# Five staging places for weights, four row buffers and a reordered VectorE list in a graph layer with a routed FFN

### Which function is being tuned?

```python
def _L0_gnn_ref(x, adj, W, b):
    rowsum = adj.sum(axis=1)
    d = jnp.where(rowsum > 0, rowsum ** (-0.5), 0.0)
    return relu((d[:, None] * adj * d[None, :]) @ x @ W + b)

def _L0_ffn_ref(x, gate_w, gate_b, w1, b1, w2, b2):   # D = 256, H = 1024, E = 8
    raw = softmax(x @ gate_w + gate_b)
    top_w, top_idx = top_k(raw, 2)
    gates = (one_hot(top_idx, 8) * top_w[..., None]).sum(-2)
    h = gelu(einsum('td,edh->teh', x, w1) + b1, approximate=False)
    return einsum('ted,te->td', einsum('teh,ehd->ted', h, w2) + b2, gates)

x = x + _L0_gnn_ref(layernorm(x), adj, W, b)
x = x + _L0_ffn_ref(layernorm(x)[None], gate_w, gate_b, w1, b1, w2, b2)[0]
```

### What does the change do?

The staging places become five (`HOME` says which matrix goes to which): the fifth is the buffer of `b2`, whose own load moves to step 12. The load of matrix `s + 2` is queued at the head of step `s`, where the load of matrix `s + 1` stood at its end. The row buffers go from three to four.

VectorE's list of a step loses the cast of the indices, one of two one-hot compares, the copy of the token number (GpSimd writes it) and the four small operations that made the bound of an expert; the two multiply-and-sum operations that picked a row's slots become one multiply with the mask and one `max`. The reciprocal of the softmax sum and the gates move behind `normalise` and the low part. The inverse powers are formed once for all experts at the end, where the last expert's `norms` and power also move.

ScalarE copies the transposed row before the row's high part, adds the bound itself in one more small operation, and squares the last matrix behind the last exponential.

```diff
-RB = 3
+RB = 4
...
+HOME = [0, 1, 2, 3, 4, 0, 1, 2, 3, 4, 0, 1, 2, 3, 0, 1]
...
+        homes = [stage[:, 1, 0, :], stage[:, 1, 1, :], stage[:, 0, 0, :], stage[:, 0, 1, :],
+                 b2flat]
+
+        def raw(k):
+
+            return homes[HOME[k]]
+
+        def loads(k):
+            return HOME[:k + 1].count(HOME[k])
+
         xflat = stage[:, 0, :, :].rearrange("p q n -> p (q n)")
         x_all = xflat.rearrange("p (t d) -> p t d", d=D)
         yflat = Y[:, :, :].rearrange("p t d -> p (t d)")
-        other = stage[:, 1, :, :].rearrange("p q n -> p (q n)")
-        g = other[:, 0:2 * H].rearrange("p (b n) -> p b n", b=2)
-        hs = other[:, 2 * H:4 * H].bitcast(F16).rearrange("p (b q n) -> p b q n", b=2, q=2)
+        g = xflat[:, 0:2 * H].rearrange("p (b n) -> p b n", b=2)
+        hs = xflat[:, 2 * H:4 * H].bitcast(F16).rearrange("p (b q n) -> p b q n", b=2, q=2)
...
-            def load_weights(n, q):
-                if n == 1:
+            def load_weights(k):
+                if 2 <= k < 4:
                     sp.wait_ge(xn_ready, T)
-                if n >= 2:
-                    sp.wait_ge(lo_ready, 2 * (n - 2) + q + 1)
-                sp.dma_start(stage[:, (n + 1) % 2, q, :], t[("w1", "w2")[q]][PREP[n]])\
-                  .then_inc(w_in[n % 2][q], 16)
+                if k == 4:
+                    sp.wait_ge(rowsum_ready, T)
+                if k >= 5:
+                    sp.wait_ge(lo_ready, max(p for p in range(k) if HOME[p] == HOME[k]) + 1)
+                sp.dma_start(raw(k), t[("w1", "w2")[k % 2]][PREP[k // 2]])\
+                  .then_inc(w_in[HOME[k]], 16)
...
-            for n in range(2):
-                for q in range(2):
-                    load_weights(n, q)
-            sp.wait_ge(rowsum_ready, T)
-            sp.dma_start(b2r[:, :, :], t["b2"]).then_inc(late_in, 16)
+            for k in range(5):
+                load_weights(k)
             for s in range(T):
+                if 3 <= s < 12:
+                    load_weights(s + 2)
+                if s == 12:
+                    sp.wait_ge(lo_ready, 10)
+                    sp.dma_start(b2r[:, :, :], t["b2"]).then_inc(late_in, 16)
+                if s in (13, 14):
+                    load_weights(s + 1)
                 sp.wait_ge(x1_ready, s + 1)
                 i = ORDER[s]
                 sp.dma_start(out[i * P:(i + 1) * P, :], x1[:, s % 2, :])\
@@ -290,8 +304,6 @@
                     sp.wait_ge(x1_stored[(s + 1) % 2], 16 * ((s + 1) // 2))
                     sp.wait_ge(xn_ready, T + s)
                     load_x(s + 1)
-                if s >= 3 and (s + 1) // 2 < E:
-                    load_weights((s + 1) // 2, (s + 1) % 2)
...
-            pool.memset(cum[:, 0, :], 0.0)
...
-            pool.affine_select(out=before[:, :], in_=before[:, :], compare_op=ALU.is_ge, fill=1.0,
+            pool.affine_select(out=upto[:, :], in_=upto[:, :], compare_op=ALU.is_gt, fill=1.0,
...
+            iota(cum[:, 0, :], [[REGION // P, E]], 0, 0)
...
+                    b = (s - 2) % RB
+                    if s >= 2 + RB:
+                        pool.wait_ge(scattered[b], 16 * TOPK * ((s - 2) // RB))
+                    iota(row[:, b, IDCOL:IDCOL + 1], [[0, 1]], ORDER[s - 2] * P, 1)\
+                        .then_inc(id_ready, 1)
+                    pool.wait_ge(id_ready, s - 1)
                     pool.wait_ge(slot_ready, s - 1)
-                    b = (s - 2) % RB
...
+                k = 2 * n + q
+                act.wait_ge(w_in[HOME[k]], 16 * loads(k))
                 if n or q:
-                    act.wait_ge(squares, 3 * n + q)
-                act.activation(junk, stage[:, (n + 1) % 2, q, :], ACT.Square,
+                    act.wait_ge(squares, 4 * n + q)
+                act.activation(junk, raw(k), ACT.Square,
                                accum_out=ss[:, n, q:q + 1]).then_inc(squares, 1)
                 if q == 1:
-                    act.wait_ge(squares, 3 * n + 2)
-                    act.activation(junk[:, 0:HT], b1[:, PREP[n], :], ACT.Square,
-                                   accum_out=ss[:, n, 2:3]).then_inc(squares, 1)
+                    act.wait_ge(squares, 4 * n + 2)
+                    act.activation(junk[:, 0:HT], b1[:, PREP[n], :], ACT.Square, scale=1.5,
+                                   accum_out=bias_ss[:, :]).then_inc(squares, 1)
+                    act.wait_ge(squares, 4 * n + 3)
+                    act.activation(ss[:, n, 2:3], ss[:, n, 0:1], ACT.Identity,
+                                   bias=bias_ss[:, :], scale=2.0 * D).then_inc(squares, 1)
...
+                    copy_xnT(T + s)
                     act.wait_ge(xn_ready, T + s + 1)
                     if s >= RB:
                         act.wait_ge(scattered[s % RB], 16 * TOPK * (s // RB))
                     act.activation(row[:, s % RB, 0:D].bitcast(F16)[:, 0:D], xn[:, s % 2, :],
                                    ACT.Copy, scale=XSCALE).then_inc(row_hi, 1)
-                    copy_xnT(T + s)
                 if 1 <= s < T - 1:
                     hi_part((s - 1) // 2, (s - 1) % 2)
-                if s + 1 < T:
+                if s < T - 3:
                     square_sum((s + 1) // 2, (s + 1) % 2)
+                if s == T - 2:
+                    square_sum(E - 1, 0)
+            square_sum(E - 1, 1)
...
+                        act.wait_ge(inverses_ready, 1)
...
-                dve.tensor_copy(row[:, s % RB, IDCOL:IDCOL + 1], tokid[:, ORDER[s]:ORDER[s] + 1])
...
-            def to_float(found):
+            def one_hot(found):
                 dve.wait_ge(dve_chain, found)
-                return mark(dve.tensor_copy(idxf[:, :], idx8[:, 0:TOPK]))
-
-            def one_hot(s, indices):
-                dve.wait_ge(dve_chain, indices)
-                for k in range(TOPK):
-                    last = dve.tensor_scalar(oh[:, s % 2, k, :], iota8[:, :], idxf[:, k:k + 1],
-                                             None, ALU.is_equal)
-                return mark(last)
+                return mark(dve.tensor_tensor(
+                    oh[:, :, :], iota8[:, :].unsqueeze(1).to_broadcast([P, TOPK, E]),
+                    idx8[:, 0:TOPK].unsqueeze(2).to_broadcast([P, TOPK, E]), ALU.is_equal))
 
             def chosen(s, one_hot_):
-                b = s % 2
                 dve.wait_ge(dve_chain, one_hot_)
-                return mark(dve.tensor_tensor(mask[:, b, :], oh[:, b, 0, :], oh[:, b, 1, :],
+                return mark(dve.tensor_tensor(mask[:, s % 2, :], oh[:, 0, :], oh[:, 1, :],
                                               ALU.add))
...
-                dve.tensor_tensor(base[:, :], psum_rank(s), eoff[:, :], ALU.add)\
+                dve.tensor_tensor(own[:, :], psum_rank(s), mask[:, s % 2, :], ALU.mult)\
                    .then_inc(rank_read, 1)
 
             def own_ranks(s):
                 dve.wait_ge(rank_read, s + 1)
-                for k in range(TOPK):
-                    last = dve.tensor_tensor_reduce(tmp8[:, k, :], oh[:, s % 2, k, :], base[:, :],
-                                                    1.0, 0.0, ALU.mult, ALU.add, slotf[:, k:k + 1])
-                return mark(last)
+                return mark(dve.max(slots8[:, :], own[:, :]))
 
             def slots(s, ranks_):
                 dve.wait_ge(dve_chain, ranks_)
-                dve.tensor_copy(slot[:, s % RB, :], slotf[:, :]).then_inc(slot_ready, 1)
-
-
-
-
-            def bias_share(n):
+                dve.tensor_scalar(slot[:, s % RB, :], slots8[:, 0:TOPK], -1.0, None, ALU.add)\
+                   .then_inc(slot_ready, 1)
+
+
+
+
+            def exponents(n):
                 dve.wait_ge(norm_psum, n + 1)
-                return mark(dve.tensor_scalar(ntmp[:, :], psum_norm[:, 2:3], 2.0, None, ALU.mult))
-
-            def bounds(n, share):
-                dve.tensor_copy(nsum[:, 0:2], psum_norm[:, 0:2])
-                dve.wait_ge(dve_chain, share)
-                dve.scalar_tensor_tensor(nsum[:, 2:3], psum_norm[:, 0:1], 2.0 * D, ntmp[:, :],
-                                         ALU.mult, ALU.add).then_inc(norm_sum, 1)
-
-            def exponents(n):
+                dve.tensor_scalar(mexp[:, PREP[n], :], psum_norm.bitcast(I32), 24, None,
+                                  ALU.logical_shift_right).then_inc(norm_sum, 1)
+
+            def powers(n):
                 dve.wait_ge(norm_sum, n + 1)
-                return mark(dve.tensor_scalar(mexp[:, :], nsum[:, :].bitcast(I32), 24, None,
-                                              ALU.logical_shift_right))
-
-            def powers(n, exponents_):
-                dve.wait_ge(dve_chain, exponents_)
-                dve.tensor_scalar(sc[:, PREP[n], :], mexp[:, :], -float(EXPO_UNIT),
+                dve.tensor_scalar(sc[:, PREP[n], :], mexp[:, PREP[n], :], -float(EXPO_UNIT),
                                   204.0 * EXPO_UNIT, ALU.mult, ALU.add).then_inc(scale_ready, 1)
```

(105 more changed lines are left out.)

### What does the profiler show before the change?

The page is one execution under the profiler, slowest core; times in us unless marked ns, Lnnn a source line. Parts: engine busy times, 40 slices in busy tenths (PEclk is TensorE's granted clock), DMA queues, the critical chain, the costliest instruction groups (busy, mean ns, idle before and its releaser), DMA issues.

```text
span 410.4 us, 10435 instructions
## 1 busy us (share of the span) xinstructions
PE 364.0 (89%) x3281; PEld 299.8 (73%) x3281; DVE 306.1 (75%) x1018; ACT 236.0 (58%) x507; POOL 134.1 (33%) x125
## 2 busy tenths in 40 slices
PE   0999999987989879925999999999999999999980
PEld 0788878876878767814778787878788787878760
DVE  3999962499888987897787677777777777777760
ACT  1793122577777776773566655666666666666630
POOL 3412220056465425360143323333333333333231
PEclk9999999999999998965999999999999999999995
DMA  7999998037676657523136454334333334333222
GB/s 273 424 420 419 408 287 338 28 98 260 204 251 213 238 195 246 206 80 68 29 54 145 68 55 54 54 54 55 55 53 46 50 48 52 54 53 54 28 28 26
DMA packets 47284, 59.20 MB, mean 144 GB/s; under 512 B 29824, under 2 KB 41344, under 8 KB 43008
## 3 DMA queue, kind: packets, MB, share of 16 engines
q1 hardware_dynamic: 39360, 48.64, 37.3%
q0 software_dynamic: 7152, 9.46, 14.0%
q10 hardware_dynamic: 720, 0.44, 0.5%
HBM read 39.42 MB, written 13.99 MB: 130 GB/s over the span
## 4 chain that ended last, share of the span: by engine, by line
PE 78%; DVE 9%; DMA 5%; ACT 3%; issue 2%; SPq 1%; POOLq 0%; POOL 0%; ACTq 0%
PE PS L985 20%; PE PS L1125 16%; PE PS L1112 9%; PE PS L1114 9%; PE PS L1113 9%; PE PS L1126 8%; PE PS L964 4%; DMA stage<-w_in 4%; DVE arena L773 2%; ACT scratch L454 2%; PE PS L955 2%; DMA stage<-x_in 1%; PE PS L972 1%; PE PS L997 1%; DVE stats L548 1%
## 5 line engine op out<-in xcount | busy, mean ns | idle before, releaser
L515 ACT ACTIVATE stage<-PS,b,inv 128x128 f32<-128x128 f32 x312 | 125.9, 454 | 84.8 <-PE PS L1114 84.8
L1112 PE MATMUL PS<-Y,arena 128*128 128x128 f16 x624 | 122.3, 221 | 9.1 <-DVE arena L773 7.7
L985 PE MATMUL PS<-Y,arena 128*128 128x256 f32 x512 | 123.4, 390 | 0.0
L1113 PE MATMUL PS<-Y,arena 128*128 128x128 f16 x624 | 122.4, 221 | 0.0
L1114 PE MATMUL PS<-Y,arena 128*128 128x128 f16 x624 | 122.4, 221 | 0.0
L1125 PE MATMUL PS<-arena,stage 128*128 (+1 forms) x312 | 117.7, 379 | 0.0
L395 POOL DMA_INDIRECT y_out<-Y,idu x39 | 64.0, 1641 | 155.8 <-DVE Y L922 133.0
L985 PEld LDWEIGHTS PS<-Y,arena 128*128 128x128 f32 x512 | 94.8, 193 | 11.4
L1112 PEld LDWEIGHTS PS<-Y,arena 128*128 (+1 forms) x624 | 61.9, 99 | 44.7 <-issue 9.3
L1126 PE MATMUL PS<-arena,stage 128*128 (+1 forms) x312 | 85.0, 273 | 0.0
L893 DVE TENSOR_SCALAR stage<-stage,sc 128x512 f16<-128x512 f32 x78 | 38.0, 487 | 44.7 <-ACT stage L515 44.1
(11 more groups left out here) (111 smaller groups left out, 374.9 us busy)
## 6 DMA issues: line engine op xcount, KB each, us to landing
arena<-adjT_in SPq DMA_DIRECT2D x16, 1024.0 KB, 24.9
stage<-w_in SPq DMA_DIRECT2D x16, 1024.0 KB, 5.6
xs<-pad SPq DMA_DIRECT2D x17, 132.5 KB, 10.1
stage<-x_in SPq DMA_DIRECT2D x4, 512.0 KB, 7.0
x<-x_in SPq DMA_DIRECT2D x16, 128.0 KB, 2.2
y_out<-x SPq DMA_DIRECT2D x16, 128.0 KB, 1.7
b2r<-b_in SPq DMA_DIRECT2D x1, 1024.0 KB, 13.2
Y<-xs SPq DMA_TRANSPOSE x39, 3.3
```

What stands on the lines that cost most here:

```text
L515: act.activation(g[:, j % 2, h * P:(h + 1) * P], psum_h(h), ACT.Gelu, bias=b1[:, bass.ds(e, 1), h:h + 1].rearrange("p a b -> p (a b)"), sc ...
L985: last = pe.matmul(r, arena[:, c:c + P], Y[:, k, :], start=(k == 0 and not (i < EARLY and i % 2)), stop=(k == T - 1), skip_group_check=True)
L1112: pe.matmul(o, hi, x_hi, start=(k == 0), stop=False)
L1113: pe.matmul(o, hi, x_lo, start=False, stop=False)
```

### How long did it take before?

| | us |
|---|---|
| median of 3 runs (411.7 to 414.21) | 412.6 |
| the profiled execution | 412.26 |
| its span in the trace | 410.4 |
| TensorE busy | 364.0 (89%) |
| VectorE busy | 306.1 (75%) |
| ScalarE busy | 236.0 (58%) |
| TensorE's lines in the chain of waits | 78% |
| VectorE's lines in the chain of waits | 9% |

### What did the forecast say?

The second stage was taken as bound by TensorE, busy 37.1 of 40 us, with VectorE nearly as full at 35.8. Gains of 5.7 + 0.9 + 2.5 = 9.1 us gave 403.5 us, between 399.5 and 408.5.

### Did it help?

Faster: a run takes 0.71% less time than it did.

| | before | changed |
|---|---|---|
| median of 20 runs each, us | 413.59 | 411.17 (406.9 to 412.71) |
| ratio to the kernel before, 95% interval | | 0.9929 (0.9905 to 0.9953) |
| the profiled execution, us | 412.26 | 410.32 |
| its span in the trace, us | 410.4 | 408.4 |
| TensorE busy | 364.0 | 363.3 |

The change gave 0.7%, some 2.4 us in the medians, where 9.1 us were forecast. VectorE's work fell by 10 us, and the time by a quarter of that.

A forecast was written before the change was run, and what follows sets the result against it.

The forecast's parts named there:

- two thirds of TensorE's idle time: Second stage, 85 to 160 us: shorter VectorE list and earlier loads take back 5.7 of 8.5 us idle.
- TensorE's wait for the squares of the weights: Second stage: 4.0 us, should vanish as a fifth place and earlier queueing give the load a whole step more.
- a clock that stays up: Second stage, last stretch: TensorE's clock of 0.91 costs some 1.8 us; half, 0.9 us, comes back.
- The end of the stage: Second stage, last row's chain: loses the 2.0 us wait for squares, the cast and a compare; 2.5 us gained.
- the third stage: After the second stage: stays as it is, no gain or loss counted.
- The way to a slower kernel: Before first gelu: last norm, high parts, inverses outlast scatter, add 3 us; rows held: 415 us; over 1% slower: 0.04.

### Why was the prediction wrong?

**The main cause of the small gain.** Forecast were 9.1 us, and the medians fell by 2.4. TensorE's wait for the normalised row is in the main a chain of dependent operations, not the length of VectorE's list. The prediction put 8.0 us of waits down to that list and took two thirds of TensorE's idle time back from a shorter list and earlier loads. TensorE's two waits, for the row and for the squares, were 12.0 us in all in the first trace of the kernel before and 12.1 us in the second; in both traces of the kernel changed they are 9.8 us, without the one for the last expert's squares, which no longer holds a row. These 2.2 us are about the gain.

A short step is one in which 11 of the 16 products of its tile were done in the first stage, so that only five are left. Here is the chain in one of the kernel changed (start, length, what, in brackets the idle time before it):

```profile
149.51 0.48 DVE L652 SCALAR_TENSOR_TENSOR W<-PS,dinv,gnnb 128x256 f32<-128x256 f32 x1 [0.26 <-PE PS L993]
149.67 1.54 PE L993 MATMUL PS<-Y,arena 128*128 128x256 f32 x6
...
150.05 0.41 DVE L659 SCALAR_TENSOR_TENSOR x<-W,x 128x256 f32<-128x256 f32 x1
...
150.52 0.42 DVE L664 BATCH_NORM_STATS2 stats<-x 128x6 f32<-128x256 f32 x1
...
151.06 0.15 DVE L668 BATCH_NORM_AGGREGATE mv<-stats 128x2 f32<-128x6 f32 x1
...
151.26 0.15 DVE L672 TENSOR_SCALAR veps<-mv 128x1 f32<-128x1 f32 x1
...
151.50 0.57 POOL L372 TENSOR_TENSOR rstd<-veps,halves 128x1 f32<-128x1 f32 x1 [2.02 <-DVE veps L672]
...
152.10 0.41 DVE L681 TENSOR_SCALAR xn<-x,mv,rstd 128x256 f32<-128x256 f32 x1 [0.36 <-POOL rstd L372]
...
152.57 0.44 PE L963 MATMUL PS<-identf,xn 128*128 128x128 f32 x2 [1.35 <-DVE xn L681]
```

From `linear`, VectorE's first operation on a row's product, to the transposes are 152.57 - 149.51 = 3.06 us, and VectorE itself idles 0.36 us in it. TensorE has three products (1.54 us as modelled) to fill them. The same step in the kernel before:

```profile
151.01 1.54 PE L985 MATMUL PS<-Y,arena 128*128 128x256 f32 x6
...
151.38 0.48 DVE L629 SCALAR_TENSOR_TENSOR W<-PS,dinv,gnnb 128x256 f32<-128x256 f32 x1
...
154.53 0.44 PE L955 MATMUL PS<-identf,xn 128*128 128x128 f32 x2 [1.98 <-DVE xn L658]
```

There the piece took 154.53 - 151.38 = 3.15 us. The change shortened the chain by 0.09 us. The rest of its gain in this step is that `linear` starts 0.16 us ahead of the three products and no longer 0.37 us behind them: VectorE reaches it without a queue and even waits 0.26 us for the product. So the waits in these steps fell from 1.46, 2.07, 0.30, 1.68 and 1.98 us to four of 1.32 to 1.35, which is 2.1 us; in the second trace of the kernel before they were 1.45, 1.64, 1.69 and 1.65 us, which is 1.1 us more than after the change. VectorE's list gave up 10 us in 16 steps, 0.6 us a step and not about 1. A shorter list would not have helped more: with VectorE relieved by 20 us more of work in these steps (the low parts made as copies) TensorE's waits stayed at 1.32 to 1.36 us, the row steps at 103.3 us and the time at 410.5 us. That shows that the list had no more to give.

The Trainium skill, in "Perfetto Trace Analysis", section "Optimization Strategy", says to look at the gaps of the engine in question and to make what they wait for start sooner or finish faster; it adds that one gap repeating over a stretch can point to too few buffers. The traces agree with the first: with `linear` sooner the wait in the step above fell from 1.98 to 1.35 us. The repeating gap of 1.35 us was the same with four and with five staging places, so it was no matter of these; the row buffers were not varied.

**The wait for squares.** The prediction said that TensorE's wait for the squares of the weights would vanish with the fifth place and the earlier load. ScalarE's wait for the loads fell from 10.0 to 3.3 us, as it said, but one wait of 1.71 us stays in the row steps, where the kernel before had 1.13 us at the same step in one trace and 1.42 us in the other. The cause is ScalarE's own list in that step, in the kernel changed:

```profile
112.14 0.38 ACT L432 ACTIVATE xnT<-PS 128x256 f32<-128x256 f32 x1 [2.95 <-PE PS L963]
112.50 0.42 ACT L506 ACTIVATE row<-xn 128x256 f16<-128x256 f32 x1
112.82 1.99 ACT L489 ACTIVATE arena<-stage,sc 128x2048 f16<-128x2048 f32 x1
114.71 1.89 ACT L471 ACTIVATE scratch<-stage 128x2048 bf16<-128x2048 f32 x1
...
117.06 0.29 ACT L478 ACTIVATE ss<-ss,bias_ss 128x1 f32<-128x1 f32 x1
```

ScalarE did not wait for the matrix; it takes it only behind the transposed row, the row's high part and another matrix's high part. From the transposes (111.72) to the sum of the squares (117.41) are 5.69 us. The added small operation, 0.29 us, is part of them. When one more product was put in front of the transposes in the short steps, the waits for the row fell to 0.9 us, but the steps stayed as long, since this second chain hangs on the same transposes: from them to the sum of the squares it was 5.65 to 5.66 us at all four, with and without that product. So the steps are held by two chains side by side, over VectorE and over ScalarE. No run shortened either of them, so what that would give is not shown.

**What paid.** With four staging places and the loads queued as in the kernel before, all else of the change kept, the kernel took 412.9 us, a ratio of 0.9989 (0.9956 to 1.0022): the gain of the change was gone. TensorE then waited 5.8 us for squares, where it waited 1.7 us with five places. So the shorter list and the fifth place with its earlier loads pay together: the list makes the rows come sooner, and with four places the loads take that back. The place and the earlier loads were not parted, and what they give with the old list was not run.

**The clock.** The prediction hoped for 0.9 us from a clock that stays up. It stayed down as before: one stretch at 0.66 in the row steps of the kernel before, and about as much in those of the kernel changed (0.75 and 0.91 in the ten us from 115 on), some 1.7 us in both, an estimate from these clocks. So nothing of the 0.9 us came. Runs of the two kernels at equal mean clock differ by 2.5 us in the two groups that hold most runs, about the same as the medians.

**The end of the stage.** Forecast were 2.5 us, as the last row's chain would lose the last wait for squares and a cast. It gave 0.7 us. In the kernel before TensorE waited 2.0 us for squares and then 0.5 us for the normalised row; in the kernel changed it waits 2.75 us for that row. Both waits ran beside the same chain, so taking one away uncovered the other. Behind it GpSimd, which scatters the rows, took 0.9 us longer: the last two rows' slots came 2.1 us apart instead of 3.1, and a row's two scatters take 2.5 us with their gaps. Writing a row's token number one row ahead won 0.14 us of it. The first transposed load then took 4.1 us from its issue to the first product instead of 2.8; over five further runs of the kernel changed and its variants this was 2.9 to 3.0 us three times and 3.9 us twice, and in the kernel before 2.8 and 2.9 us. What decides it stays open.

**What was right.** The direction, most of the end of ScalarE's wait for the loads (10.0 to 3.3 us), TensorE's unchanged work, and the third stage (221.5 and 221.6 us). The way to a slower kernel, the last expert's late power and high parts held up in the first gelu, did not happen: they ended before the first product on routed rows. The steps that failed are two. The row steps were to give 5.7 us of TensorE's idle time and 0.9 us of its clock, 6.6 us in all, as if a shorter list and earlier loads could take back two thirds of the idle time; they gave 2.9 us, since the four waits of 1.35 us, 5.4 us in all, stand for a chain that neither touches, and 1.7 us were left of the wait for squares. The end of the stage was to give 2.5 us; it cost 1.5 us in the two traces, 1.3 us of which are the late first load that stays open.

### What carries over to other kernels?

A wait on an engine that is 90% busy can be a queue or a chain. Follow the waited-for result back from operation to operation: if the pieces touch, or the engine even idles between them, and the wait has the same length at each place, its list has nothing to give, and a shorter chain or more work of the waiting engine ahead of it has to do it. Then look for a second chain that hangs on the same operation: here the one over ScalarE kept the steps as long as they were. Before a second wait on the same path is counted as gain, see whether it ran beside the first. When one engine gets faster, price the next in the row, here GpSimd with 2.5 us a row, at the new distance of its inputs.

### What did the runs show of the hardware?

- A copy of 128x2048 float16 on VectorE took 0.69 us, where the operation with two inputs that it replaced took 2.35 us. The Trainium skill has 693 ns for a copy of 2048 elements of two bytes ("VectorE: DVE Perf Modes", section "The TRN2 errata — SBUF-src ops pay a fixed extra latency per instruction"); the trace agrees.
- An indirect scatter of 128 rows took GpSimd 0.96 to 1.04 us when nothing disturbed it, with 0.30 us to the next. In the kernel changed the second scatter of a row, where it started beside a low part of VectorE's (2.35 us), took 1.7 to 2.8 us and ended 0.83 to 0.86 us behind that low part; the first one of a row kept its 1.04 us beside a low part in all rows but one (1.19 us). With the low parts made as copies GpSimd was busy 36.2 us from 88 to 171 us instead of 45.1.
- The small write of the token number took 0.12 to 0.16 us, but a scatter that stood behind it and behind slots just written started 0.74 us later. What fills this time is not settled.
- In the two traces of the kernel changed TensorE's waits for the normalised row and for the squares were equal to 0.01 us, though the times of its runs spread from 406.8 to 413.9 us. In those of the kernel before the waits for the row were 0.30 to 2.07 us in one and 1.45 to 1.69 us in the other.
